# Edge attributes laid out lane by lane, as stationary operands of eight moving columns, ahead of the histogram

**Profiler page.** One profiled execution on the slowest core, in us unless ns is written; L12 is line 12 of the kernel. 1 busy time (PEld: TensorE's weight loads), 2 busy tenths in 40 slices (PEclk: granted clock), 3 DMA queues, 4 the chain that ended last, 5 costly groups with the idle time before them and its releaser, 6 DMA issues. The chain is left out here.

```text
span 8248.8 us, 151370 instructions
## 1 busy us (share of the span) xinstructions
PE 3636.9 (44%) x47504; PEld 2808.1 (34%) x47504; DVE 5612.6 (68%) x9207; ACT 1185.4 (14%) x1356; POOL 5532.2 (67%) x5224
## 2 busy tenths in 40 slices
PE   2586787766466000387755661000133333333331
PEld 0255566666456000265554560000122222222221
DVE  2256899999789998199999899962224444444442
ACT  0010000000000776000000005752101111111110
POOL 0005777778887770578877877777357777777776
PEclk9999996677788555558999985555555555555555
DMA  2113445588688996146665888964122222222221
GB/s 94 47 48 75 125 126 187 190 277 288 221 294 259 320 326 234 29 137 196 219 187 163 275 279 284 324 232 129 59 55 78 78 78 78 78 78 78 78 78 54
DMA packets 640649, 1327.74 MB, mean 161 GB/s; under 512 B 183990, under 2 KB 288988, under 8 KB 640570
## 3 DMA queue, kind: packets, MB, share of 16 engines
q1 hardware_dynamic: 343226, 912.58, 32.5%
q0 software_dynamic: 174048, 205.59, 10.7%
q10 hardware_dynamic: 123296, 208.71, 7.1%
HBM read 823.79 MB, written 502.55 MB: 161 GB/s over the span
## 5 line engine op out<-in xcount | busy, mean ns | idle before, releaser
L623 POOL DMA_INDIRECT got<-table,src_i x3232 | 3653.2, 1130 | 985.4 <-issue 985.4
L1577 POOL DMA_INDIRECT e_got<-b_table,e_index x1616 | 1549.6, 959 | 499.7 <-issue 420.3
L1614 DVE TENSOR_TENSOR e_pre<-e_a,e_got 128x256 f32<-128x256 f32 x404 | 179.3, 444 | 1122.3 <-DMA e_got<-b_table,e_index 1102.9
L1660 PE MATMUL e_tp<-ident,e_pre 128*128 128x128 f32 x808 | 277.3, 447 | 1167.2 <-DVE e_pre L1614 1167.2
L1368 DVE TENSOR_TENSOR_SCAN s_run<-s_same,msg 128x1552 f32<-128x1552 bf16 x202 | 684.1, 3387 | 15.9 <-ACT s_same L1325 8.9
L1059 PE MATMUL fp<-pp,x_t 128*128 128x98 bf16 x9696 | 540.4, 222 | 337.9 <-DVE x_t L1016 170.4
L1332 ACT ACTIVATE acc<-s_run 128x1552 f32<-128x1552 f32 x202 | 602.2, 2981 | 562.7 <-DVE s_run L1368 295.5
L1225 PE MATMUL segps<-ident,last 128*97 128x128 f32 x2 | 1.0, 498 | 1461.3 <-PEq L136 1461.3
L1059 PEld LDWEIGHTS fp<-pp,x_t 128*128 128x128 bf16 x9696 | 508.9, 107 | 369.4 <-issue 192.3
L547 POOL DMA_INDIRECT a_starts<-xn,start_i x98 | 95.6, 975 | 757.0 <-DVE xn L591 728.3
L1669 PE MATMUL e_mp<-w_sb,e_hid 64*128 64x64 f32 x3232 | 452.2, 430 | 222.5 <-ACT e_hid L1686 114.6
(11 more groups left out here) (263 smaller groups left out, 7617.5 us busy)
## 6 DMA issues: line engine op xcount, KB each, us to landing
rows<-acc SPq DMA_DIRECT2D x202, 776.0 KB
s_back<-flow SPq DMA_DIRECT2D x202, 528.0 KB
u_lo<-edge_hots SPq DMA_DIRECT2D x202, 512.0 KB, 4.6
x_ti<-lane_hots SPq DMA_DIRECT2D x202, 512.0 KB
flow<-got ACTq DMA_DIRECT2D x138, 528.0 KB, 3.6
got<-table,src_i POOLq DMA_INDIRECT x3232
row_starts<-zero ACTq DMA_DIRECT2D x202, 256.0 KB
edge_hots<-g_lo SPq DMA_DIRECT2D x101, 512.0 KB
```

The costliest lines, as they stand in the source:

```text
L623: pool.indirect_dma_start(got[:, r, t], None, table, bass.IndirectOffsetOnAxis(ap=src_i[:, b * BT + t:b * BT + t + 1], axis=0)).then_inc(g ...
L1577: pool.indirect_dma_start(got[:, u, t], None, b_table, bass.IndirectOffsetOnAxis(ap=index[:, u, t:t + 1], axis=0)).then_inc(gathered[u], 16)
```

**Starting point.**

- time, median of 3 runs: 8225.61 us (8225.06 to 8230.73)
- the profiled execution: 8250.72 us, span 8248.8 us
- busy in the span: TensorE / weight loads / VectorE: 3636.9 / 2808.1 / 5612.6 us
- busy in the span: ScalarE / GpSimd: 1185.4 / 5532.2 us
- granted TensorE clock by slices of 206 us, tenths of full speed, the first 14: 9 9 9 9 9 9 6 6 7 7 7 8 8 5
- TensorE busy in the same slices, tenths: 2 5 8 6 7 8 7 7 6 6 4 6 6 0
- DMA rate in the same slices, GB/s: 94 47 48 75 125 126 187 190 277 288 221 294 259 320

**Task.**

```python
def _kgconv(x, src, dst, e, W, b, ai_w, ai_b, aj_w, aj_b, ew_w, ew_b):
    x = x @ W.T + b
    alpha = x[dst] @ ai_w.T + ai_b + (x[src] @ aj_w.T + aj_b) + (e @ ew_w.T + ew_b)
    ...
e = r @ rel_w.T + rel_b          # r: edge attributes, 206250 x 32; e: x 64
```

**Patch.** The host now lays the attributes out as 32 x 4 rows (attribute and quarter of a lane) by 404 x 128 columns (place in the quarter, lane). For each of the 404 places, the 128 x 128 block of the attributes is the stationary operand and `v_q`, 128 x 8, the moving one, so that the result is 128 lanes x 8 and lies as `z` does. The blocks are loaded in 26 slabs of 16 (8 KB per partition, a ring of four), all 404 products come before the histogram, without a loop, and every 64 places ScalarE copies the results from two PSUM tiles into `z[0]` and `z[1]` with two strided copies. The DRAM tensor `term_rows`, its stores and the read-back are gone. `zeros` takes the part of `z[0]` as the source of a store of zeros.

```diff
@@ -48,9 +48,10 @@
 RING = 4
 assert NBATCH % RING == 1
 QUARTERS = P // R
-SPAN = P * BT // QUARTERS
+QW = W // QUARTERS
+SLAB = 16
+SLABS = -(-QW // SLAB)
 TURNS = NBATCH // RING
-FIRST_TURNS = (TURNS + 1) // 2
 assert TURNS % 2 == 1
 KEPT_EARLY = (TURNS * 3 // 4, TURNS * 16 // 25)
 EXP_AFTER = (TURNS * 16 // 25, TURNS * 11 // 25)
@@ -171,7 +172,7 @@
         const_rows = dram("const_rows", [8, BT * P], BF16)
         lane_hots = dram("lane_hots", [P, W * P], BF16)
         edge_hots = dram("edge_hots", [P, W * P], BF16)
-        term_rows = dram("term_rows", [2 * QUARTERS, EP // QUARTERS], F32)
+
 
 
         src_i = sb("src_i", [P, W], I32)
@@ -240,12 +241,10 @@
             hist = pb("hist", [P, NB], F32, c)
             rel_q = sb("rel_q", [D, QUARTERS, R], F32, c)
             v_q = sb("v_q", [P, 2, QUARTERS], F32, c)
-            attr_in = sb("attr_in", [P, RING, SPAN], F32, c)
-            terms = sb("terms", [2 * QUARTERS, RING, SPAN], F32, c)
-            terms_p = [pb(f"terms_p{j}", [P, SPAN], F32, c) for j in range(2)]
-            v_ready, terms_ready, terms_copied, terms_back = (sem(f"t_{n}") for n in ("v", "re", "co", "ba"))
+            attr_in = sb("attr_in", [P, RING, SLAB * P], F32, c)
+            terms_p = [pb(f"terms_p{j}", [P, RING * SLAB, 2 * QUARTERS], F32, c) for j in range(2)]
+            v_ready, terms_ready, terms_copied = (sem(f"t_{n}") for n in ("v", "re", "co"))
             attr_loaded = [sem(f"t_lo{r}") for r in range(RING)]
-            terms_out = [sem(f"t_ou{r}") for r in range(RING)]
 
             edges_in, small_in, made = sem("edges_in"), sem("small_in"), sem("made")
             chain, hot_ready, hot_used = sem("chain"), sem("hot_ready"), sem("hot_used")
@@ -273,7 +272,7 @@
 
 
                     sp.wait_ge(zeroed, 1)
-                    sp.dma_start(a_starts.rearrange("(p t) f -> p (t f)", p=P), z[0][:, :]).then_inc(filled, 16)
+                    sp.dma_start(a_starts.rearrange("(p t) f -> p (t f)", p=P), zeros[:, :]).then_inc(filled, 16)
                     sp.dma_start(table[NP:TABLE, :], zero[:, 0:FW]).then_inc(filled, 16)
                     sp.dma_start(a_table[NP:TABLE, :], zero[:, 0:D]).then_inc(filled, 16)
                     sp.dma_start(b_table[NP:TABLE, :], zero[:, 0:D]).then_inc(filled, 16)
@@ -290,39 +289,26 @@
                     sp.wait_ge(filled, 16 * 14)
                     for k in range(2):
                         sp.wait_ge(dig_out[k], 16 * ((BITS + 2 - k) // 2))
-                    for r in range(RING):
-                        sp.wait_ge(terms_out[r], 16 * ((NBATCH - 1 - r) // RING + 2))
-                    for k in range(2):
-                        sp.dma_start(z[k][:, :], term_rows[k * QUARTERS:(k + 1) * QUARTERS, :].rearrange("q m -> (q m)")
-                                     .rearrange("(p t) -> p t", p=P)).then_inc(terms_back, 16)
-                    sp.wait_ge(terms_back, 32)
 
                 @block.scalar
                 def _(act):
-                    for r in range(RING):
-                        act.sem_inc(terms_out[r], 16)
-                    act.sem_inc(terms_copied, 2)
-
-                    def load(b, r):
-                        act.dma_start(attr_in[:, r], attr_t[:, bass.ds(b * SPAN, SPAN)]).then_inc(attr_loaded[r], 16)
-
-                    def copy(b, r, turn):
-                        act.wait_ge(terms_ready, b + 1)
-                        act.wait_ge(terms_out[r], 16 * turn)
-                        act.activation(terms[:, r], terms_p[r % 2][0:2 * QUARTERS, :], ACT.Copy).then_inc(terms_copied, 1)
-                        act.wait_ge(terms_copied, b + 3)
-                        act.dma_start(term_rows[:, bass.ds(b * SPAN, SPAN)], terms[:, r]).then_inc(terms_out[r], 16)
-
-                    for b in range(RING + 1):
-                        if b:
-                            copy(b - 1, b - 1, 1)
-                        load(b, b % RING)
-                    with act.Fori(0, TURNS - 1) as i:
-                        for u in range(1, RING + 1):
-                            copy(i * RING + (u + RING - 1), (u - 1) % RING, i + 2)
-                            load(i * RING + (u + RING), u % RING)
-                    for b in range(NBATCH - 1, NBATCH):
-                        copy(b, b % RING, b // RING + 1)
+                    def load(c):
+                        m = slice(c * SLAB * P, min((c + 1) * SLAB, QW) * P)
+                        act.dma_start(attr_in[:, c % RING, 0:m.stop - m.start], attr_t[:, m]).then_inc(attr_loaded[c % RING], 16)
+
+                    for c in range(min(RING, SLABS)):
+                        load(c)
+                    for c in range(SLABS):
+                        act.wait_ge(terms_ready, c + 1)
+                        if c + RING < SLABS:
+                            load(c + RING)
+                        if c % RING == RING - 1 or c == SLABS - 1:
+                            g = c // RING
+                            low, high = g * RING * SLAB, min((c + 1) * SLAB, QW)
+                            for k in range(2):
+                                act.activation(z[k][:, :].rearrange("p (q m) -> p q m", q=QUARTERS)[:, :, low:high],
+                                               terms_p[g % 2][:, 0:high - low, k * QUARTERS:(k + 1) * QUARTERS].rearrange("p m q -> p q m"),
+                                               ACT.Copy).then_inc(terms_copied, 1)
 
                 @block.gpsimd
                 def _(pool):
@@ -349,7 +335,7 @@
                     n[0] += 1
                     then(dve.memset(zero[:, :], 0.0))
                     dve.wait_ge(made, 5)
-                    dve.memset(z[0][:, :], 0.0).then_inc(zeroed, 1)
+                    dve.memset(zeros[:, :], 0.0).then_inc(zeroed, 1)
                     then(dve.tensor_scalar(ident[:, :], iota[:, :], lane[:, 0:1], None, ALU.is_equal))
                     then(dve.tensor_copy(identb[:, :], ident[:, :]))
                     then(dve.tensor_copy(iota_t[:, :, :], bcast(iota[:, :], [P, P, BT])))
@@ -376,7 +362,7 @@
                     then(dve.tensor_tensor(through[:, :], dstl_f[:, :], dst0_f[:, :], ALU.is_equal))
                     then(dve.tensor_tensor(through[:, :], through[:, :], strad[:, :], ALU.mult))
 
-                    then(dve.memset(zeros[:, :], 0.0))
+                    dve.wait_ge(zeroed, 1)
                     then(dve.tensor_tensor_scan(goes_on[:, 1:W], cont[:, 1:W], zeros[:, 1:W], 1.0, ALU.mult, ALU.add))
                     then(dve.tensor_reduce(dst0_f[:, :], goes_on[:, 1:W], AX.X, ALU.add))
                     then(dve.tensor_tensor(first_end[:, :], first_end[:, :], dst0_f[:, :], ALU.add))
@@ -451,11 +437,16 @@
                     pe.sem_inc(hot_used, 2)
                     pe.wait_ge(v_ready, QUARTERS)
 
-                    def attr_terms(b, r, turn):
-                        pe.wait_ge(attr_loaded[r], 16 * turn)
-                        pe.wait_ge(terms_copied, b + 1)
-                        pe.matmul(terms_p[r % 2][0:2 * QUARTERS, :], v_q[:, :, :].rearrange("p k q -> p (k q)"),
-                                  attr_in[:, r], start=True, stop=True).then_inc(terms_ready, 1)
+                    def attr_terms(c):
+                        g = c // RING
+                        pe.wait_ge(attr_loaded[c % RING], 16 * (g + 1))
+                        if g > 1 and c % RING == 0:
+                            pe.wait_ge(terms_copied, 2 * (g - 1))
+                        for m in range(c * SLAB, min((c + 1) * SLAB, QW)):
+                            last = pe.matmul(terms_p[g % 2][:, m - g * RING * SLAB],
+                                             attr_in[:, c % RING, (m - c * SLAB) * P:(m - c * SLAB + 1) * P],
+                                             v_q[:, :, :].rearrange("p k q -> p (k q)"), start=True, stop=True)
+                        last.then_inc(terms_ready, 1)
 
                     def add_batch(b, r, start=False, stop=False):
                         pe.wait_ge(hot_ready, b * 2 + 2)
@@ -464,13 +455,12 @@
                                              start=start and t == 0, stop=stop and t == BT - 1)
                         last.then_inc(hot_used, 1)
 
-                    over_batches(pe, attr_terms, 0, FIRST_TURNS)
+                    for c in range(SLABS):
+                        attr_terms(c)
                     add_batch(0, 0, start=True)
                     with pe.Fori(0, TURNS // 2) as i:
                         for u in range(1, 2 * RING + 1):
                             add_batch(i * (2 * RING) + u, u % RING)
-                            if u % 2 == 0:
-                                attr_terms((i + FIRST_TURNS) * RING + u // 2, u // 2 % RING, i + (FIRST_TURNS + u // 2 // RING + 1))
                     for b in range(NBATCH - RING, NBATCH):
                         add_batch(b, b % RING, stop=b == NBATCH - 1)
                     pe.wait_ge(sums_ready, 1)
@@ -1768,8 +1758,8 @@
     arrays["dst"] = edges(inputs["dst"], PAD_NODE)
```

(4 more changed lines are left out.)

**Estimate beforehand.** TensorE's order of work was taken to bound the first phase: 30.6 us start + 162 attributes + 177 histogram = 370 us against 624, so 254 us go. Predicted 7972 us, range 7905 to 8040 us.

**Outcome.** New time over old: 0.9722, so faster.

| | before | after |
|---|---|---|
| time, median | 8226.47 us (8225.06 to 8230.73, 4 runs) | 7998.38 us (7997.67 to 7999.06, 4 runs) |
| ratio, 95% interval | | 0.9722 [0.9705, 0.9739] |
| end of the first phase's histogram | 624.2 us | 396.05 us |

The changed kernel is faster by 228.1 us. The prediction was 7972 us, range 7905 to 8040, faster.

A forecast was written before the change was run, and what follows sets the result against it.

The forecast's parts named there:

- a round of matmul, copy, store and reload: First phase before the change: ten attribute batches alone take about 60 us, 18.7 us of it matmuls, 5.9 us a turn.
- the first phase's end sets the kernel's: The change acts on the first phase alone; nothing after it changes but its start, so 254 us go.
- three terms: First phase: start 30.6 us, attributes 162 us and histogram 177 us sum to 370 us, against 624 before.
- The start: First attribute product on TensorE, taken at 30.6 us as in the kernel before.
- A pass: Attribute products: 808 passes at 0.20 us each, 162 us in all (0.13 to 0.25 us a pass: 105 to 202).
- the price is the weight load and not the moving columns: Attribute products: a pass costs the load of 128 f32 weight columns, not the eight moving columns.
- A histogram batch: Histogram, undisturbed after the attributes: 1.75 us a batch, 177 us for 101 batches (167 to 197).
- the new form of the product together with the ring: Attribute part: 404 products of two passes take 162 us; four slabs hide load latency, needing 164 GB/s.
- the interleaving as a loss: Histogram before: each later attribute batch interrupts two histogram batches and drains the two one-hot buffers.
- The rival: Slices 7 to 13: granted clock falls to 0.5, costing 350 us, end about 8320 us; chance of slower 0.02.
- the reason given against it: Against the clock fall: the full clock was granted through all of the first phase before; later stages also await VectorE and DMA.

**Why the prediction was right, and what it missed.**

**The main cause.** The kernel before issued each 256 KB attribute load only after the copy of the batch before it, so that TensorE sat idle for 243 us before its attribute matmuls, 209 of them in the part without a histogram and 34 between histogram batches. The changed kernel issues its loads four slabs ahead, and no such wait is left. With that one thing done to the kernel before (loads four batches ahead, all else old) it took 7976.9 us instead of 8228.0; with also the order of the changed kernel, 7996.4 us, against 7998.4 us of the changed kernel. The changed kernel without the lookahead took 8116.1 us.

**Right: the time lay in waits, in a round of matmul, copy, store and reload, and the first phase's end sets the kernel's.** The phase ended 228.15 us earlier and the median fell by 228.1 us. What comes after it was not touched: 7998.38 - 396.05 = 7602.3 us after, and 8226.47 - 624.2 = 7602.3 us before.

**Right in kind, small by 26 us in sum: three terms.** The sum of start, attributes and histogram put the histogram's end at 370 us; it was 396.05.
- The start was taken as unchanged, 30.6 us. It came at 40.66 us. Four slabs of 1 MB now go to the DMA engines ahead of the small inputs that TensorE's first product needs: 3.9 MB more in 10.1 us, about 390 GB/s. SyncE's issue of the node features, ahead of the small inputs in its queue, lasted 15.47 us instead of 5.40. With three of the slabs held back it lasted 8.10 us, the first attribute product came at 33.5 us and the kernel took 7989.7 us. This term was left out and could have been read beforehand: the diff puts the loads first, and the slices give rates.
- A pass was priced at 0.20 us from four early passes with 128 f32 weight columns. It measured 0.2134 us, 172.4 us in place of 162. The next two passes of the same early rows, between 28.91 and 29.33 us, gave 0.21 us. That the price is the weight load and not the moving columns held: passes with 128 f32 weight columns came 0.20 to 0.21 us apart with 33, with 2 and with 8 moving columns. By the Trainium skill, page "TensorE: Matmul & The Clock Gate", section "LDWEIGHTS (loading the stationary operand)", a load takes P / 1.2 ns for P columns, 107 ns for 128. An f32 pass measured twice that, the bf16 histogram products came about 98 ns apart (32 in 3.31 us, the last 0.28 us long), and products of a later stage, with 128 bf16 weight columns too, about 40 ns apart at a granted clock of 0.50 (three in 0.30 us, the last 0.22 us long). So the figure is not the price of a product here, and the measured ones are used.
- A histogram batch was priced at 1.75 us and took 1.81, 6 us in all. Each turn of two batches has a wait for `hot_blk` (0.38, later about 0.2 to 0.3 us) beside the 3.37 us of products.

**Not seen: what the time was bought with.** The prediction credited the new form of the product together with the ring. The swap itself does not cut TensorE's work here: in the kernel before, 512 f32 columns moving past 8 weight columns took 0.83 us a pass from start to start (two passes in 1.87 us, the last 1.04 us long), and the same data as four loads of 128 weight columns take 4 x 0.2134 = 0.85 us. With all attributes first and its loads ahead the old form even needed less of TensorE, 107.7 us of matmuls against 172.4 us, since its clock was at the upper level there; but ScalarE's copies paced it. Nor was there much to gain from layout and trip through DRAM together: the old form kept both and, with the same order and lookahead, came within 2 us (its attribute part took 178.9 us, 6.5 more, and began 8.1 us earlier). And moving the attributes wholly ahead of the histogram was a small loss: with lookahead in both, the interleaved order took 7976.9 us and the other 7996.4 us. Attribute products between histogram batches fill time in which TensorE would wait for VectorE: its waits before the histogram's products came to 0.7 us in the one and 14.8 us in the other. The prediction counted the interleaving as a loss, because each attribute batch in between drains the two one-hot buffers. They were used up after each pair of batches, but VectorE refilled them while the attribute product ran: in the kernel before TensorE waited for them 0.7 us in all 101 batches, and 12.9 us in the changed kernel. The group by line of the kernel before:

```profile
L463 PE MATMUL hist<-hot_blk,hot_lo 128*128 128x49 bf16 x1616 | 166.7, 278 | 0.7 <-DVE hot_blk L149 0.7
```

**The rival did not come.** By it, denser work early on would bring a lower clock in the later stages and an end at about 8320 us; what comes after the first phase took 7602.3 us on both sides. But the reason given against it, that the full clock was granted through all of the first phase before, rested on a row that does not show it (next section but one).

**What to carry to other kernels.**

When a ring has four buffers, look at where the load is issued, not at how many buffers there are: a load issued after the last consumer's copy leaves the engine a full landing time idle at every turn, and issuing the loads four batches ahead gave 251 us of 8228 here, without a new layout. Before a layout or an order is changed to cure such waits, undo the wait alone and time it. And count what large first loads push back: 3.9 MB more ahead of small inputs put the start off by 10 us, of which 7 came back by holding three of the four loads.

**What the runs showed of the hardware that was not expected.**

**A granted clock of 1.00 at the start of a trace was no sign of the full clock.** With its loads ahead, the old kernel shows a second speed of the same instruction. In the kernel before, the two passes of an attribute product took 1.87 us all through the first phase. In the kernel with loads ahead they did so for the first products, which ran back to back from 32.93 us on, and took 1.02 us from 39.10 us on. The granted clock stands at 1.00 in both, for the stretch from 37 to 60 us too. The timeline of the one with loads ahead:

```profile
32.93 5.68 PE L457 MATMUL terms_p<-attr_in,v_q 128*8 128x512 f32 x8 [0.89 <-DVE v_q L362]
39.10 1.02 PE L457 MATMUL terms_p<-attr_in,v_q 128*8 128x512 f32 x2 [0.49 <-ACT terms L312]
```

A pass was 1.04 us long in the one (median) and 0.59 us in the other, and the second pass starts 0.83 and 0.43 us after the first, so the first level is half of the other: 1.2 and 2.4 GHz. In the kernel with loads ahead the clock falls to 0.50 within the first histogram products, behind attribute batches in which TensorE was busy for 3.33 us in 6, and the pair takes 1.87 us again. It stays at 0.50 to the end of the phase, with TensorE busy without a gap. Its busy times by stretch (TensorE's matmuls and weight loads, VectorE, ScalarE, GpSimd, granted clock, DMA share, GB/s):

```profile
120.00:126.00 6.00, 3.33 (x7) 0.29 (x6) 0.00 (x0) 2.01 (x4) 0.00 (x0) 1.00 0.52 154
126.00:140.00 14.00, 13.24 (x91) 8.47 (x92) 8.33 (x10) 2.48 (x5) 0.00 (x0) 0.62 0.35 100
140.00:160.00 20.00, 20.00 (x137) 12.60 (x135) 13.26 (x16) 2.17 (x5) 0.00 (x0) 0.50 0.20 56
```

The changed kernel shows the same. Its granted clock is 1.00 up to a first fall at 1,046 us. These are the busy times of TensorE's matmuls in three stretches around the fall (with granted clock, DMA share, GB/s), and below them one group of products in the same three stretches:

```profile
1000.00:1038.00 38.00, 17.89 (x307) 1.00 0.38 119
1039.50:1045.80 6.30, 4.13 (x110) 1.00 0.51 143
1046.50:1086.00 39.50, 33.86 (x585) 0.50 0.59 196
```

```profile
L934 PE MATMUL gp<-g_val,g_lo 128*128 128x49 bf16 x222 | 13.7, 218 | 0.0
L934 PE MATMUL gp<-g_val,g_lo 128*128 128x49 bf16 x79 | 3.2, 184 | 0.0
L934 PE MATMUL gp<-g_val,g_lo 128*128 128x49 bf16 x425 | 26.2, 218 | 0.0
```

A product took 218 ns on average at a granted 0.50, 184 ns at 1.00, and 218 ns in the first stretch, which is said to be at 1.00 too.

The likeliest reading is that a trace shows 1.00 until its first recorded change, that the first phase before ran at 1.2 GHz, and that the nines at the start of the row by slices are no measurement. The Trainium skill, page "TensorE: Matmul & The Clock Gate", section "Seeing it yourself", says that such records have been observed to be unreliable; the durations here agree. Whether TensorE was at the upper level in the changed kernel's attribute part can't be read from its row and isn't shown. Both old forms with loads ahead have their fall from the upper level on record, within their first histogram products, and the changed kernel has none before 1,046 us; that speaks for the lower level.

**The histogram's pace does not depend on that clock.** 32 products took 3.30 us right behind attribute passes of 0.59 us, and 3.31 to 3.33 us where the row says 0.50. The f32 products with 512 moving columns and the bf16 products of the later stage above did show two speeds. The old kernel with loads ahead runs its 48 interleaved ones at the lower level, 1.7 us apiece against 0.86 at the upper, and is still the fastest of all.
